# Second layer of a graph network: the 32 couples of blocks of a chunk written out instead of a loop over groups of four

**Profiler page.** How to read it: one execution, slowest core, us unless ns; L and a number is a source line. 1 busy time by engine, 2 the same in 40 slices (tenths; PEclk the granted TensorE clock), 3 DMA queues, 4 the chain that set the end, 5 groups by cost and what they waited for, 6 DMA issues and landing times. The chain is left out here.

```text
span 11597.9 us, 312144 instructions
## 1 busy us (share of the span) xinstructions
PE 9612.6 (83%) x112903; PEld 7135.9 (62%) x112904; DVE 9626.6 (83%) x10885; ACT 5035.9 (43%) x4193; POOL 3.2 (0%) x6
## 2 busy tenths in 40 slices
PE   1588888888919999999999999965999947888884
PEld 0588888888904444444444444435999936888884
DVE  3577777778868888888888888878999969999996
ACT  3555555554201111111111111105999937888883
POOL 0000000000000000000000000000000000000000
PEclk6899999999959999999999999987999978999997
DMA  6999999998431111111111111113333327777774
GB/s 213 320 288 285 284 290 285 290 283 238 114 130 31 31 31 33 31 31 32 30 32 31 32 31 33 31 60 117 100 100 100 100 76 166 152 153 152 153 153 117
DMA packets 1983778, 1496.03 MB, mean 129 GB/s; under 512 B 1675042, under 2 KB 1808674, under 8 KB 1948452
## 3 DMA queue, kind: packets, MB, share of 16 engines
q1 hardware_dynamic: 1956644, 1467.15, 49.5%
q10 hardware_dynamic: 26752, 23.54, 0.7%
HBM read 747.97 MB, written 338.69 MB: 94 GB/s over the span
## 5 line engine op out<-in xcount | busy, mean ns | idle before, releaser
L755 PE MATMUL p_rowv<-p_hot,p_parts 128*128 x16920 | 3910.1, 382 | 96.4 <-issue 15.4
L755 PEld LDWEIGHTS p_rowv<-p_hot,p_parts 128*128 x16920 | 1654.2, 98 | 2295.8 <-issue 690.7
L831 DVE TENSOR_TENSOR p_best<-p_rowv,p_best x2050 | 2507.2, 1223 | 427.2 <-PE p_rowv L755 374.2
L435 DVE SCALAR_TENSOR_TENSOR p_s_m<-p_s_negs,p_s_d,p_s_mask 128x1024 bf16<-128x1024 f32 x1536 | 1881.1, 1280 | 746.1 <-DMA p_s_mask<-maskn 639.6
L809 ACT CAST p_order<-p_count 128x512 bf16<-128x512 f32 x1032 | 579.3, 588 | 3835.7 <-PE p_count L746 3835.7
L471 PE MATMUL p_s_acc<-p_s_rhs,p_s_m 128*128 128x66 bf16 x49152 | 2161.3, 193 | 22.1 <-issue 22.1
L1212 PE MATMUL p_acc<-p_vals,p_wT 128*128 128x128 f32 x16384 | 2048.0, 279 | 0.1
L1212 PEld LDWEIGHTS p_acc<-p_vals,p_wT 128*128 128x128 f32 x16384 | 1959.1, 196 | 1.0 <-ACT p_wT L1161 0.3
L471 PEld LDWEIGHTS p_s_acc<-p_s_rhs,p_s_m 128*128 128x128 bf16 x49152 | 1888.9, 97 | 24.0 <-issue 23.9
L822 DVE TENSOR_SCALAR p_hot<-p_order,p_turn 128x1024 bf16 x2820 | 1320.2, 480 | 246.1 <-issue 221.6
L466 PE MATMUL p_s_acc<-p_s_rhs,p_s_mask 128*128 128x132 bf16 x12288 | 1412.0, 223 | 0.9 <-issue 0.9
(11 more groups left out here) (203 smaller groups left out, 4169.0 us busy)
## 6 DMA issues: line engine op xcount, KB each, us to landing
p_s_raw<-in_adj SPq DMA_DIRECT2D x256, 1024.0 KB, 6.6
p_neg<-negn SPq DMA_DIRECT2D x512, 512.0 KB, 4.0
maskn<-p_s_one SPq DMA_DIRECT2D x256, 512.0 KB, 8.5
negn<-p_s_neg SPq DMA_DIRECT2D x256, 512.0 KB, 9.3
p_s_rhs<-rhs SPq DMA_DIRECT2D x512, 214.0 KB, 3.5
p_s_negs<-rows SPq DMA_DIRECT2D x8, 2048.0 KB, 15.7
rhs<-p_o_r SPq DMA_DIRECT2D x4, 3168.0 KB, 10.4
sums<-p_s_st ACTq DMA_DIRECT2D x8, 1584.0 KB, 16.5
```

The lines of the kernel that those rows point to most:

```text
L435: nc.vector.scalar_tensor_tensor(m1[:, k % 2, hd], negs[:, ch % 2, hd], hd_cols[:, bass.ds(i * STEPS + k, 1), hd:hd + 1].rearrange("p a c ...
L755: last = nc.tensor.matmul(rowv[:, bass.ds(s % ROWS, 1), h].rearrange("p a c -> p (a c)"), parts[:, part, bass.ds(pair * 2 + side, 1)].rear ...
L831: nc.vector.tensor_tensor(cols_, rowv[:, bass.ds((s + ROWS - LAG) % ROWS, 1)].rearrange("p a h c -> p (a h c)"), cols_, ALU.max).then_inc( ...
```

**Timings so far.**

- time, median of 3 runs: 11598.14 us (11586.62 to 11610.43)
- the profiled execution's own time: 11599.77 us
- its span in the profile: 11597.9 us
- TensorE (PE) busy over the span: 9612.6 us (83%)
- VectorE (DVE) busy over the span: 9626.6 us (83%)
- ScalarE (ACT) busy over the span: 5035.9 us (43%)
- product matmuls of the second layer, TensorE busy: 3910.1 us, 16,920 matmuls, first at 3455.7 us, last at 7740.7 us
- mean granted TensorE clock: 0.934 of full speed

**Task.**

```python
def _L1_gnn_ref(x, adj):            # second layer, CHUNK = 128
    def step(carry, a):
        mask = a != 0
        masked = jnp.where(mask[:, :, None], x[None, :, :], neg)
        m = jnp.max(masked, axis=1)
        has_nbr = jnp.any(mask, axis=1)
        out = jnp.where(has_nbr[:, None], m, jnp.zeros((), x.dtype))
        return (carry, out)
    _, out = lax.scan(step, None, adj_chunks)
    return out.reshape(n, d)

x = _layernorm(x + _L0_gnn_ref(x, adj, ...))
x = _layernorm(x + _L1_gnn_ref(x, adj))
x = _layernorm(x + _L2_gnn_ref(adj, x, ...))
x = _layernorm(x + _L3_gnn_ref(x, ..., adj, 8192))
```

**Modification.** On TensorE and VectorE the loop over eight groups of four couples is replaced by 32 couples written out inside the loop over chunks. The base is loaded once for each chunk, and each couple's lower bound is the upper bound of the couple in front. The values' address in `products` becomes a constant. TensorE loads the next couple's word before the first of the three inner loops, where it was before the third; VectorE loads it where it did. The last bound of a chunk is no longer loaded anew on VectorE. Arithmetic, the number of steps, and the waits between engines are the same.

```diff
@@ products
-                                parts[:, part, bass.ds(pair * 2 + side, 1)].rearrange("p a c -> p (a c)"),
+                                parts[:, part, pair * 2 + side],
@@ TensorE
-                with pe.Fori(0, NI) as i:
-                    low = base_of(pe, ch * NPR + i * RING)
-                    word = word_of(pe, ch * NPR + i * RING)
-                    for k in range(RING):
-                        pair = i * RING + k
-                        q = ch * NPR + pair
-                        edge = edges(low, word)
-                        r = (k + LOOK) % RING
-                        pe.wait_ge(mask_in[r], (ch * NI + i + 1 + (k + LOOK) // RING) * 32)
-                        counts(q + LOOK, r, (0, 1))
-                        with pe.Fori(edge[0], edge[1]) as s:
-                            products(s, pair, (0,))
-                        counts(q + LOOK, r, (2,))
-                        with pe.Fori(edge[1], edge[2]) as s:
-                            products(s, pair, (0, 1))
-                        counts(q + LOOK, r, (3,))
-                        if k + 1 < RING:
-                            word = word_of(pe, q + 1)
-                        with pe.Fori(edge[2], edge[3]) as s:
-                            products(s, pair, (1,))
-                        low = edge[3]
+                low = base
+                word = word_of(pe, ch * NPR)
+                for pair in range(NPR):
+                    q = ch * NPR + pair
+                    edge = edges(low, word)
+                    r = (pair + LOOK) % RING
+                    pe.wait_ge(mask_in[r], (ch * NI + (pair + LOOK) // RING + 1) * 32)
+                    counts(q + LOOK, r, (0, 1))
+                    if pair + 1 < NPR:
+                        word = word_of(pe, q + 1)
+                    with pe.Fori(edge[0], edge[1]) as s:
+                        products(s, pair, (0,))
+                    counts(q + LOOK, r, (2,))
+                    with pe.Fori(edge[1], edge[2]) as s:
+                        products(s, pair, (0, 1))
+                    counts(q + LOOK, r, (3,))
+                    with pe.Fori(edge[2], edge[3]) as s:
+                        products(s, pair, (1,))
+                    low = edge[3]
@@ VectorE
-                with dve.Fori(0, NI) as i:
-                    low = base_of(dve, ch * NPR + i * RING)
-                    word = word_of(dve, ch * NPR + i * RING)
-                    for k in range(RING):
-                        q = ch * NPR + i * RING + k
-                        edge = edges(low, word)
...
-                        if k + 1 < RING:
-                            word = word_of(dve, q + 1)
...
-                q = ch * NPR + NPR - 1
-                last = edges(base_of(dve, q), word_of(dve, q))[3]
+                low = base_of(dve, ch * NPR)
+                word = word_of(dve, ch * NPR)
+                for pair in range(NPR):
+                    k = pair % RING
+                    q = ch * NPR + pair
+                    edge = edges(low, word)
...
+                    if pair + 1 < NPR:
+                        word = word_of(dve, q + 1)
...
                 for k in range(LAG):
-                    take(last + k, ch)
+                    take(low + k, ch)
```

More of the change, by code:

```diff
@@ L859, in _ @@
-                q = ch * NPR + NPR - 1
-                last = edges(base_of(dve, q), word_of(dve, q))[3]
+                low = base_of(dve, ch * NPR)
[4 more added lines that the diff above has]
+                    edge = edges(low, word)
+                    dve.wait_ge(order_ready, q * 2 * HALVES + 2 * HALVES + 2)
+                    dve.sem_inc(pair_begun, 1)
+                    with dve.Fori(edge[0], edge[1]) as s:
+                        pick(s, k, 0, s - edge[0]).then_inc(hot_ready, 1)
+                        take(s, ch)
+                    with dve.Fori(edge[1], edge[2]) as s:
+                        pick(s, k, 0, s - edge[0])
+                        pick(s, k, 1, edge[3] - 1 - s).then_inc(hot_ready, 1)
+                        take(s, ch)
+                    if pair + 1 < NPR:
+                        word = word_of(dve, q + 1)
+                    with dve.Fori(edge[2], edge[3]) as s:
+                        pick(s, k, 1, edge[3] - 1 - s).then_inc(hot_ready, 1)
+                        take(s, ch)
+                    dve.wait_ge(hot_ready, edge[3])
+                    dve.sem_inc(pair_done, 1)
+                    low = edge[3]
```

**Predicted.** The prediction took the stage to be bound by TensorE and VectorE together. Its terms, 73 + 5 - 8 = 70 us less, gave 11,528 us, with a range of 11,470 to 11,615 us.

**Outcome.** Change in run time: -1.3%.

The changed kernel took 11446.52 us (median of 4 runs, 11434.86 to 11455.58) beside 11598.05 us for the kernel before: a ratio of 0.9869, with a 95% interval of 0.9851 to 0.9886. That is 152 us less, about twice the 70 us of the forecast.

The account below looks back on a forecast made before the run.

Parts of the forecast that it names:

- The stop belongs to the group's top, and 56 of the 64 go: 73 us.: Top of each group of four couples: jump back and two register loads stop TensorE 1.3 us; 56 go, 73 us.
- Of the 11.1 us in which TensorE waited for a pick, 5 us were to go.: TensorE's waits for VectorE's picks: perhaps 5 of 11.1 us go, as VectorE no longer comes late at group tops.
- The constant address saves register work that mostly hides.: Values' address in the products: making it constant saves register work that mostly hides; no term in the sum.
- VectorE's and TensorE's word loads give back 8 us.: Word loads: one more per group on VectorE, TensorE's moved before a couple's first steps; 0.03 us a couple, 8 us lost.
- Eight chunk starts keep their loads and a jump.: Eight of the 64 group tops are chunk starts, keeping loads and jump, so left out of the 73 us.
- The strongest way to a slower kernel: Longer chunk code stops the instruction stream: 1.3 us at 192 other couples adds 250 us, about 11,850 us; slower 0.16.

**Why the prediction missed: a step held to be hidden was the larger part.**

**Main cause.** The kernel became 152 us faster (ratio 0.9869, interval 0.9851 to 0.9886), and the largest part is the constant address of the values. With that alone, in the unchanged loop over groups (all products made with the values of the first eight blocks, the same instructions on data), the kernel took 11466.87 us, a ratio of 0.9910 (0.9893 to 0.9926): 104 us by the ratio (113 us by the medians, as the kernel before took 11579.68 us beside it). Writing the couples out then gives 76 us more: written out with the constant address, and with TensorE's word load left before the third loop, it took 11411.33 us, ratio 0.9845 (0.9829 to 0.9861), so (0.9910 - 0.9845) x 11,598 = 76 us. Moving TensorE's word load to the front gives 28 us back: (0.9869 - 0.9845) x 11,598. In sum 104 + 76 - 28 = 152 us. The last two are differences of two ratios with 0.17% on each side, so each is good to some 25 us, and by the times alone the order of the first two is not certain. The stage in the traces, from the first product matmuls to the last, decides it: 4287 us before, 4172 us with the constant address alone, 4114 us with the couples written out too, 4136 us in the changed kernel. That is 115 + 58 - 22 = 151 us.

**"The stop belongs to the group's top, and 56 of the 64 go: 73 us." Right in the mechanism, and about right in size.** Measured with the constant address in both kernels it was 76 us by the times and 58 us by the stage in the traces: the 56 boundaries themselves became 87 us shorter (185 to 98 us), and dearer chunk starts and later steps took the rest back. TensorE's stops before the first ranking matmuls fell from 79.6 us to 1.9 us. The prediction named two register loads and the jump back. With the loads put back into a written-out kernel, a boundary at a former top went from 1.83 to 3.21 us, and with the jump too it had been 3.62 us, so the loads are the greater part.

**Of the 11.1 us in which TensorE waited for a pick, 5 us were to go. It went the other way.** Those waits went from 11.1 us in 15 to 50.9 us in 73, and to 30.2 us with the constant address alone. With TensorE's steps shorter, VectorE's picks, 1.53 us apart, are what it waits for in steps with the first block alone.

**"The constant address saves register work that mostly hides." Wrong; this is the step that failed.** It was given 0 us and is worth 104 us. The prediction took TensorE's and VectorE's work on data as the two bounds. But a step with one block is six matmuls, which follow at 1.295 us a step in the changed kernel (the median with the second block alone), and in the kernel before such steps began 1.55 to 1.58 us apart, with the weight loads idle for 0.55 to 0.60 us ahead of each step and "issue" as the releaser. The profile's waits had this in plain sight, 687.7 us in 1,412 waits of weight loads for "issue" in the stage, and the prediction read past it. These stops are TensorE's own instruction stream: waits, loop arithmetic and the register instructions for the addresses. The constant address took 7,053 of the last out, 2 to 5 a step. With that alone the steps with the first block alone fell from 1.60 to 1.49 us on average, where VectorE's pace of 1.53 us now holds most of them, and those with the second block alone from 1.49 to 1.35 us. The reverse shows the same: a written-out kernel with a register address and one register instruction more in its steps with the first block alone had them 1.68 us apart instead of 1.58, while those with the second block alone, with the register instructions of the kernel before, stayed at 1.57. Steps with both blocks, twelve matmuls, stayed at 2.50 to 2.51 us on average in every kernel, as there the matmuls set the pace.

**"VectorE's and TensorE's word loads give back 8 us." Right in direction, too small.** The prediction gave VectorE one word load more for each group, which is misread: a group had four before, one at its top and three between couples, and four couples have four now. TensorE made 256 word loads in both kernels, and what went is the loads of the base, 72 to 8. VectorE's share was not measured alone. Moving TensorE's load alone costs 28 us. In front of the first loop it stands between the ranking matmuls and the first product: couples inside a group were 2.11 us apart with it and 1.71 us without, and 81 of the 101 us lost at all couples' starts were caught up in the steps behind. With the addresses in registers, and one register instruction more in each such step, the same early load made that boundary 2.58 us. The reason for the position was sound in one respect: with register addresses, a load before the third loop made the step into that loop 2.96 us long, against 2.80 us for the fourth couple of a group, which had no load. With the constant address this step takes 2.80 us either way, so there the load was already hidden and had no cause to move.

**"Eight chunk starts keep their loads and a jump." They cost more than they did.** At the start of a chunk in the changed kernel both engines jump back over 32 couples:

```profile
5027.11 1.89 PE L773 MATMUL p_rowv<-p_zero 128*128 128x512 bf16 x4 [4.37 <-issue]
...
5028.79 1.06 PE L746 MATMUL p_count<-p_mask,p_pre 128*128 128x512 bf16 x2
```

TensorE stood 4.37 us, the longest of the seven ends of a chunk with another behind it; at the others it stood 1.38 to 4.03 us. At the two shortest it then waited 5.17 and 4.86 us more for VectorE's first pick, as VectorE's own stream had stopped. In the kernel before it stood 0.99 us at the place shown. The start and end of all chunks took 70 us instead of 55. The Trainium skill, page "Runtime: NRT & Kernel Launch", section "Instruction fetch mechanics", says that a taken branch whose target is outside the fetched window has to wait until the target is brought in. The trace agrees with that in the 4.37 us and in the instruction transfers of the whole execution, 6.19 and 1.93 MB on the two queues beside 4.42 and 0.92 MB before; no run here took the fetch alone. After that stop the next matmuls ran at half the rate: the granted clock from 5027.0 to 5032.5 us was 0.50, the 1.2 GHz level, and 1.00 in the stretch behind it. That is no extra cost of the longer jump: in the kernel before it was 0.50 from 5075.3 to 5080.0 us too, behind the same chunk's start, and over the stage 72 us at 0.50 before stand against 58 us after.

**The strongest way to a slower kernel, "code eight times as long stops at many more places", did not come.** With the constant address the written-out code has no new stops inside a chunk: at the former group tops the engines go on as between any two couples, 1.76 and 1.71 us. Still, the two written-out kernels with a register address were slower than the kernel before (ratios 1.0064 and 1.0086). Both had one register instruction more in nearly every step of the first two loops, and the step into the third loop, with the word load in front of it, took 3.19 us instead of 2.92. The likely reason, not shown by a run of its own, is that TensorE's stream had no lead left to hide that load. In steps with equal register instructions the long code cost nothing that can be seen (1.574 us beside 1.570 us with the second block alone). A written-out kernel with exactly the register instructions of the kernel before was not run, so what the long code costs elsewhere in that case stays open. For the change itself it doesn't matter, since there the address is a constant.

**What to carry to other kernels.**

In a short inner loop, count the instructions of TensorE's stream beside its matmuls: where weight loads stand idle with "issue" as the releaser again and again, and the matmuls of a step take less time than the steps are apart, register instructions are on the path (one more cost 0.10 us a step here), and a constant address may be the cheapest gain, up to the pace of the next engine. When one edit does several things, give each a price of its own; here the smallest line of the diff was the largest part, and one line was a cost. A load into a register belongs where the stream has a lead, behind long work, and not just ahead of short steps.

**What the runs showed of the hardware that was not expected.**

- One register instruction more in TensorE's loop of six weight loads and six matmuls lengthened the step by 0.10 us (1.58 to 1.68 us), although its record is 0.032 us long. As FUSED_REGOPS in place of ALU_OP, the extra instruction cost the same. Steps of the same kernel without the extra one kept their length (1.57 us).
- Two register loads from SBUF with their arithmetic, on TensorE and VectorE both, lengthened a boundary between couples by 1.38 us (1.83 to 3.21 us).
- At a jump back over 32 couples of code TensorE stood still for 1.38 to 4.37 us and VectorE for 4.12 to 6.27 us. The granted clock was 0.50 for the 5.5 us behind the longest stop, as it also was behind the shorter stops of the kernel before.
